# A fourth staging buffer, and other orders of work at the start, in the middle and at the end of a graph-attention and expert kernel

### What does this kernel compute?

```python
def _L0_xattn_ref(h, adj_raw, Wq, Wk, gamma_raw):   # N = 512, H = 4, TOP_K_RATIO = 0.3
    ...
    sim = jnp.einsum('bhnd,bhmd->bnm', Q, K) / (jnp.sqrt(jnp.float32(d)) * H)
    k = max(1, int(n * TOP_K_RATIO))
    topk_vals = jax.lax.top_k(sim, k)[0]
    threshold = topk_vals[:, :, -1:]
    sparse_mask = (sim >= threshold).astype(sim.dtype)
    A_learned = jax.nn.sigmoid(sim) * sparse_mask
    A_learned = (A_learned + jnp.swapaxes(A_learned, -1, -2)) * 0.5
    gamma = jax.nn.sigmoid(gamma_raw)
    return (1.0 - gamma) * adj_raw + gamma * A_learned

def weight_quant(w):
    scale = 1.0 / jnp.maximum(jnp.mean(jnp.abs(w)), EPS)
    return jnp.clip(jnp.round(w * scale), -1.0, 1.0) / scale

def activation_quant(x):
    scale = 127.0 / jnp.maximum(jnp.max(jnp.abs(x), axis=-1, keepdims=True), EPS)
    return jnp.clip(jnp.round(x * scale), -128.0, 127.0) / scale

def expert_ffn(x, gw, uw, dw):   # bitlinear quantises both of its operands
    gate = bitlinear(x, gw)
    up = bitlinear(x, uw)
    activated = up * jnp.square(jax.nn.relu(gate))
    return bitlinear(activated, dw)
...
x = x + _L0_xattn_ref(ctx_512, _layernorm(x, axis=-1), L0_xattn_Wq, L0_xattn_Wk, L0_xattn_gamma_raw)
x = x + _L0_ffn_ref(_layernorm(x, axis=-1), ...)   # softmax router, top 2 of 8 experts
```

### Which lines change?

- Four staging buffers for loads instead of three; still three output buffers (OUTS). The expert matrix that stays in the fourth buffer's place waits until that buffer was read.
- At the start the loads of x come before those of the weights, similarities use four PSUM banks instead of two, and matrix 0's magnitude follows the last similarity. The variances of x and of the similarities get separate inverse square roots, the latter (it only places the search's interval) with two Newton steps instead of three and without the copy.
- Magnitudes 21 to 23 move behind the adjacency: 21 follows the last x1 rows, 22 and 23 follow the quantised rows. Rounding of 22 and 23 and their clips go to VectorE, after the token table.
- The last batch's maxima and minima of x1 are taken tile by tile, beside its statistics. The router's first three operations precede the quantisation coefficients.
- Rows are clipped and stored batch by batch, batches 0 and 1 after the ranks, 2 and 3 after the one-hot matrices. Buffers of the one-hot stage move from the arena to the output buffers.
- The constants by tile are made later, between roundings. The down product of the tile before the last goes ahead of the last one's transposes.

```diff
     NW = E * MATS
-    STAGES = 3
+    STAGES = 4
+    OUTS = 3
+    PER_ROUND = 3
     ROWS_AHEAD = 4
...
         stage_at = (EXPERTS_IN * MATS - 2 * STAGES) * WLEN
-        stage = [arena_w[:, stage_at + 2 * s * WLEN:stage_at + 2 * (s + 1) * WLEN].bitcast(F32) for s in range(STAGES)]
+        own_at = [stage_at + 2 * WLEN * ((s + 1) % STAGES) for s in range(STAGES)]
+        stage = [arena_w[:, at:at + 2 * WLEN].bitcast(F32) for at in own_at]
         slot_w = arena_w[:, :]
...
         row_weight = [carve(1) for _ in range(2)]
-        slots = carve(3 * PAIRED).bitcast(I32).rearrange("p (n s) -> p n s", n=3)
-        tile_of = carve(PAIRED // 2).bitcast(BF16)
-        place_in = carve(PAIRED // 2).bitcast(BF16)
-        token_parts = carve(2 * TILES).rearrange("p (n i) -> p n i", n=2)
+        beside_rt = w_out[0][:, 2 * 14 * TT * E:].bitcast(F32)
+        slots = beside_rt[:, 0:3 * PAIRED].bitcast(I32).rearrange("p (n s) -> p n s", n=3)
+        tile_of = beside_rt[:, 3 * PAIRED:3 * PAIRED + PAIRED // 2].bitcast(BF16)
+        place_in = beside_rt[:, 4 * PAIRED:4 * PAIRED + PAIRED // 2].bitcast(BF16)
+        token_parts = beside_rt[:, 5 * PAIRED:5 * PAIRED + 2 * TILES].rearrange("p (n i) -> p n i", n=2)
         sq_sb = [carve(512) for _ in range(2)]
...
         sequence = [(e, m) for e in list(range(FIRST_KEPT, E)) + list(range(FIRST_KEPT)) for m in range(MATS)]
-        together = [(n,) for n in range(STAGES * COUNTS + 1)] + [(13, 14), (15, 16), (17, 18), (19, 20), (21, 22, 23)]
+        stage_of = [n % STAGES for n in range(20)] + [0, 1, 2, 0]
+        turn_of = [stage_of[:n].count(stage_of[n]) for n in range(NW)]
+        IN_SLOT = STAGES - 1
+        together = [(n,) for n in range(PER_ROUND * COUNTS + 1)] + [(13, 14), (15, 16), (17, 18), (19, 20), (21, 22, 23)]
         assert sum(together, ()) == tuple(range(NW)) and KEPT == 18
...
-            return w_out[n % STAGES][:, :] if n < KEPT else slot_of_matrix(*sequence[n]).bitcast(I16)
+            return w_out[n % OUTS][:, :] if n < KEPT else slot_of_matrix(*sequence[n]).bitcast(I16)
...
-            return w_out[n % STAGES][:, :].bitcast(BF16) if n < KEPT else slot_of_matrix(*sequence[n])
+            return w_out[n % OUTS][:, :].bitcast(BF16) if n < KEPT else slot_of_matrix(*sequence[n])
...
-            if STAGES <= n < KEPT:
-                eng.wait_ge(s_kept[n % STAGES], 16 * (n // STAGES))
+            if OUTS <= n < KEPT:
+                eng.wait_ge(s_kept[n % OUTS], 16 * (n // OUTS))
             if n >= KEPT:
...
                     eng.wait_ge(s_adj, last + RT)
+                else:
+                    eng.wait_ge(s_w8[IN_SLOT], stage_of.count(IN_SLOT))
...
             def load_weights(n):
-                (e, m), s = sequence[n], n % STAGES
-                if n >= STAGES:
-                    sp.wait_ge(s_w8[s], n // STAGES)
+                (e, m), s = sequence[n], stage_of[n]
+                if turn_of[n]:
+                    sp.wait_ge(s_w8[s], turn_of[n])
                 sp.dma_start(stage[s], weights_dram[m][e]).then_inc(s_w_in[s], 16)
...
             load_x(0)
-            load_x(1)
             load_ctx(2)
             load_ctx(3)
+            load_x(1)
+            load_x(2)
             load_weights(0)
-            load_x(2)
+            load_x(3)
             load_weights(1)
-            load_x(3)
             for n in range(2, NW):
...
-            sp.wait_ge(s_rows_made, 1)
             for b in range(B):
+                sp.wait_ge(s_rows_made, b + 1)
                 sp.dma_start(rows_dram[b * N:(b + 1) * N, :].rearrange("(t p) r -> p t r", p=P),
...
                 n = sequence.index((e, m))
-                sp.wait_ge(s_kept[n % STAGES], 16 * (n // STAGES) + 16)
+                sp.wait_ge(s_kept[n % OUTS], 16 * (n // OUTS) + 16)
                 return n
...
                         i = RT * b + t
-                        if i >= 2:
-                            pe.wait_ge(s_sim_copied, i - 1)
-                        nc.tensor.matmul(bank[4 + t % 2][:, :], q_sb[u][:, t * P:(t + 1) * P], k_sb[u],
+                        if i >= RT:
+                            pe.wait_ge(s_sim_copied, i - RT + 1)
+                        elif t == 2:
+                            pe.wait_ge(s_router_c, 1)
+                        nc.tensor.matmul(bank[4 + t][:, :], q_sb[u][:, t * P:(t + 1) * P], k_sb[u],
                                          start=True, stop=True).then_inc(s_sim, 1)
-            for g in range(STAGES * COUNTS + 1):
+            for g in range(PER_ROUND * COUNTS + 1):
                 weight_sums(g)
...
             logits(TT - 1)
-            weight_sums(group(21))
...
             last.then_inc(s_places, 1)
+            weight_sums(group(21))
...
             down(i - 2, 0, expert(i - 2))
+            down(i - 1, 1, expert(i - 1))
             act_T(i, 0)
-            down(i - 1, 1, expert(i - 1))
             down(i, 0, expert(i))
...
-                act.wait_ge(s_w_in[n % STAGES], 16 * (n // STAGES) + 16)
+                act.wait_ge(s_w_in[stage_of[n]], 16 * turn_of[n] + 16)
                 if n:
                     act.wait_ge(s_abs, n)
-                nc.scalar.activation(w_junk[:, :], stage[n % STAGES], ACT.Abs,
+                nc.scalar.activation(w_junk[:, :], stage[stage_of[n]], ACT.Abs,
                                      accum_out=abs_part[:, n:n + 1]).then_inc(s_abs, 1)
...
                 act.wait_ge(s_wscale, group(n) + 1)
-                nc.scalar.activation(rounded_int(n), stage[n % STAGES], ACT.Copy,
-                                     scale=wscale[:, n:n + 1]).then_inc(s_w8[n % STAGES], 1)
+                nc.scalar.activation(rounded_int(n), stage[stage_of[n]], ACT.Copy,
+                                     scale=wscale[:, n:n + 1]).then_inc(s_w8[stage_of[n]], 1)
...
                     act.wait_ge(s_sim, RT * b + t + 1)
-                    nc.scalar.mul(sim[:, RT * b + t, :], bank[4 + t % 2][:, :], SIM_SCALE).then_inc(s_sim_copied, 1)
+                    nc.scalar.mul(sim[:, RT * b + t, :], bank[4 + t][:, :], SIM_SCALE).then_inc(s_sim_copied, 1)
...
                 similarities(2 * pair)
-                if pair:
-                    magnitude(0)
                 similarities(2 * pair + 1)
+            magnitude(0)
             magnitude(1)
             for j in range(COUNTS):
-                rounded(STAGES * j)
-                for n in range(STAGES * j + 2, STAGES * j + 5):
+                rounded(PER_ROUND * j)
+                for n in range(PER_ROUND * j + 2, PER_ROUND * j + 5):
                     magnitude(n)
...
                 rounded(14 + 2 * b)
-                magnitude(15 + 2 * b)
-                magnitude(16 + 2 * b)
+                if b < B - 1:
+                    magnitude(15 + 2 * b)
+                    magnitude(16 + 2 * b)
             nc.scalar.activation(g_rest_exp[:, :], g_sig[:, :], ACT.Exp)
             x1_rows(B - 1)
-            magnitude(23)
+            magnitude(21)
             act.wait_ge(s_rmax, 1)
...
                                      scale=q_scale[:, i:i + 1]).then_inc(s_quant, 1)
-            for n in together[group(21)]:
-                rounded(n)
+            magnitude(22)
+            magnitude(23)
+            rounded(21)
...
             scale_y(i - 2, 0)
+            scale_y(i - 1, 1)
             copy_T(i, 0)
-            scale_y(i - 1, 1)
             scale_y(i, 0)
...
-            def inverse_roots(g):
-
-                v, y, t, bits = (nw[:, n, g, :] for n in range(4))
-                chain.note(V.tensor_scalar(nw[:, 0, 0, :], var[:, 0, :], EPS, None, ALU.add))
-                if g.stop > 1:
-                    chain.note(V.tensor_copy(nw[:, 0, 1, :], var[:, 1, :]))
-                chain.settle()
+            def inverse_roots(q, added, steps):
+
+                v, y, t, bits = (nw[:, n, q, :] for n in range(4))
+                chain(V.tensor_scalar(v, var[:, q, :], added, None, ALU.add))
                 chain(V.tensor_scalar(bits.bitcast(I32), v.bitcast(I32), 1, None, ALU.logical_shift_right))
                 chain(V.tensor_scalar(y.bitcast(I32), bits.bitcast(I32), -1.0, float(0x5F3759DF), ALU.mult, ALU.add))
-                for r in range(3):
+                for r in range(steps):
                     chain(V.tensor_tensor(t, y, y, ALU.mult))
...
                     chain(V.tensor_scalar(t, t, -0.5, 1.5, ALU.mult, ALU.add))
-                    chain(V.tensor_tensor(rstd[:, g, :] if r == 2 else y, y, t, ALU.mult))
+                    chain(V.tensor_tensor(rstd[:, q, :] if r == steps - 1 else y, y, t, ALU.mult))
...
                 dve.wait_ge(s_wscale, group(n) + 1)
-                V.tensor_scalar(rounded_int(n), stage[n % STAGES], wscale[:, n:n + 1], 1.0,
-                                ALU.mult, ALU.min).then_inc(s_w8[n % STAGES], 1)
+                V.tensor_scalar(rounded_int(n), stage[stage_of[n]], wscale[:, n:n + 1], 1.0,
+                                ALU.mult, ALU.min).then_inc(s_w8[stage_of[n]], 1)
```

(122 more changed lines are left out.)

### What does the profiler show before the change?

The page is one execution under the profiler, slowest core; times in us unless marked ns, Lnnn a source line. Parts: engine busy times, 40 slices in busy tenths (PEclk is TensorE's granted clock), DMA queues, the critical chain, the costliest instruction groups (busy, mean ns, idle before and its releaser), DMA issues.

```text
span 549.8 us, 7749 instructions
## 1 busy us (share of the span) xinstructions
PE 357.6 (65%) x1914; PEld 200.8 (37%) x1940; DVE 434.4 (79%) x1020; ACT 362.0 (66%) x426; POOL 129.3 (24%) x118
## 2 busy tenths in 40 slices
PE   5940000000549696962048999999969999999970
PEld 2310000000236473762033455545425555555430
DVE  6769996997988989559776888888757888888840
ACT  2686457466955867776655787776647778778740
POOL 6000100000010000000032335444444545454321
PEclk9975555555687887965558999999989999999986
DMA  7957999999699875830519876757756454535333
GB/s 251 399 229 275 371 359 434 407 392 389 275 371 384 315 267 205 312 134 1 156 33 337 260 209 140 192 100 225 208 113 143 73 88 62 85 59 77 40 39 38
DMA packets 24659, 116.10 MB, mean 211 GB/s; under 512 B 2928, under 2 KB 5232, under 8 KB 17712
## 3 DMA queue, kind: packets, MB, share of 16 engines
q1 hardware_dynamic: 12288, 76.74, 37.6%
q0 software_dynamic: 10224, 34.71, 26.1%
q10 hardware_dynamic: 2112, 4.19, 2.0%
HBM read 79.81 MB, written 35.83 MB: 210 GB/s over the span
## 4 chain that ended last, share of the span: by engine, by line
PE 40%; DVE 23%; issue 12%; ACT 11%; DMA 8%; POOL 3%; POOLq 0%; DVEq 0%; SPq 0%; ACTq 0%
PE bank L656 17%; PE bank L676 8%; DVE arena L1007 6%; ACT w_junk L720 4%; DVE w_out L936 3%; PE bank L554 3%; DMA rounded_weights<-w_out 3%; PE bank L539 3%; DVE w_out L942 2%; PE bank L666 2%; ACT arena L805 2%; DMA out<-arena,tile_tokens 2%; POOL arena L484 2%; DMA arena_w<-upT_in 2%; PE bank L577 2%
## 5 line engine op out<-in xcount | busy, mean ns | idle before, releaser
L656 PE MATMUL bank<-arena_w,arena 128*128 x610 | 143.3, 385 | 4.3 <-DVE arena L1282 1.8
L720 ACT ACTIVATE w_junk<-arena_w 128x4096 int8<-128x4096 f32 x24 | 86.7, 3614 | 37.5 <-DMA arena_w<-upT_in 17.3
L492 POOL DMA_INDIRECT out<-arena,tile_tokens x39 | 68.2, 1750 | 128.9 <-DMA out<-arena,tile_tokens 109.7
L656 PEld LDWEIGHTS bank<-arena_w,arena 128*128 128x128 bf16 x624 | 60.4, 99 | 71.1 <-issue 8.9
L523 PE MATMUL bank<-abs_part,ones_f 128*128 128x1 f32 (+2 forms) x36 | 9.9, 343 | 108.3 <-ACT w_junk L720 77.5
L1282 DVE TENSOR_TENSOR arena<-bank,arena 128x512 f32<-128x512 f32 x78 | 53.6, 687 | 27.7 <-ACT arena L818 27.6
L676 PE MATMUL bank<-arena_w,arena 128*128 x300 | 72.6, 386 | 1.1 <-issue 0.5
L814 ACT ACTIVATE arena<-bank 128x512 f32<-128x512 f32 x78 | 46.6, 598 | 40.2 <-PE bank L656 40.2
L484 POOL DMA_INDIRECT arena<-token_rows,tile_tokens x39 | 41.4, 1063 | 99.2 <-DVEq L1254 77.4
L475 POOL DMA_DIRECT2D rounded_weights<-w_out x18 | 10.5, 584 | 184.1 <-DVE w_out L942 183.9
L818 ACT ACTIVATE arena<-arena 128x512 f32<-128x512 f32 x78 | 49.2, 631 | 2.5
(11 more groups left out here) (217 smaller groups left out, 599.6 us busy)
## 6 DMA issues: line engine op xcount, KB each, us to landing
rounded_weights<-w_out POOLq DMA_DIRECT2D x18, 1024.0 KB, 11.2
arena_w<-gateT_in SPq DMA_DIRECT2D x8, 2048.0 KB, 8.2
arena_w<-upT_in SPq DMA_DIRECT2D x8, 2048.0 KB, 11.1
arena_w<-downT_in SPq DMA_DIRECT2D x8, 2048.0 KB, 11.8
arena_w<-rounded_weights SPq DMA_DIRECT2D x12, 1024.0 KB, 7.8
arena_w<-rounded_weights SPq DMA_DIRECT2D x12, 512.0 KB, 6.5
arena<-x_in SPq DMA_DIRECT2D x4, 1024.0 KB, 9.3
out<-arena ACTq DMA_DIRECT2D x4, 1024.0 KB, 6.0
```

The costliest lines, as they stand in the source:

```text
L492: pool.indirect_dma_start(sums[:, :], bass.IndirectOffsetOnAxis(ap=tile_tokens[:, i:i + 1], axis=0), y_sb[i % 2], None, compute_op=ALU.add ...
L656: last = nc.tensor.matmul(bank[2 * hf + m][:, :], xT[par][:, k, :], slot_w[:, bass.ds(at + (m * WLEN + k * I + hf * 512), 512)], start=(k ...
L720: nc.scalar.activation(w_junk[:, :], stage[n % STAGES], ACT.Abs, accum_out=abs_part[:, n:n + 1]).then_inc(s_abs, 1)
```

### How fast was the old version?

| what | value |
|---|---|
| median of 3 runs | 553.68 us (547.85 to 556.16) |
| profiled execution: time, span | 551.67 us, 549.8 us |
| PE busy | 357.6 us (65%) |
| DVE busy | 434.4 us (79%) |
| ACT busy | 362.0 us (66%) |
| DMA share, 60 to 140 us | 0.99 to 1.00 |
| PE busy in 330 to 400 us | 68.37 of 70 us |
| PE busy in 240 to 280 us | 15.04 of 40 us |
| granted TensorE clock, 240 to 280 us | 0.50 |

### What happened to the run time?

Faster: a run takes 4.0% less time than it did.

The changed kernel takes 527.12 us (median of 4 runs, 522.97 to 533.56) against 551.9 us before (median of 4): the ratio is 0.9601, with a 95% interval of 0.9542 to 0.966. By the medians it is 24.8 us faster, by the ratio 4.0%, about 22 us: the ratio and its interval are taken from the fast executions alone, the medians from all. The profiled execution after took 524.02 us with a span of 522.3 us, the one before 551.67 us with a span of 549.8 us, so the pair of traces differs by a little more, 27.5 us, than the medians do.

A forecast was written before the change was run, and what follows sets the result against it. VectorE was taken to pace the search, ScalarE the adjacency, then a serial middle, and TensorE the 39 expert tiles. Terms 5 + 2 + 13 - 2 + 3 = 21 us off 553.7 gave 532.5 us, range 524 to 544.

The forecast's parts named there:

- the start: Ahead of the first tile: shorter interval arithmetic and the later first abs sum give about 2 us.
- the fourth buffer: Ahead of the first tile: one more load starts early, removing most of an 8.74 us weight-load wait; counted as 5 us.
- the middle: Serial routing work between adjacency and expert tiles: earlier x1 rows, router and ranks start the gather 13 us earlier.
- late rounding: Rounding of matrices 22 and 23 moves to VectorE behind the gather, which gives back 2 us.
- the tail: End of the kernel: reordering the last tiles' down product and transposes makes the last scatter-add about 3 us earlier.
- the tile stage: The 39 expert tiles: bound by TensorE, whose work per tile does not change, so no gain there.
- The last x1 rows: Last batch on ScalarE: without abs sums ahead of its four x1 tiles, the last comes about 7 us earlier.
- Router and ranks: Middle: per-tile maxima and minima and the router ahead of quantisation bring it about 4 us forward; ranks skip the fourth clip.
- The strongest way to the other side: Search: a fourth load lengthens output stores, VectorE waits; with late rounding, most middle gain goes: about 546 us (within 2%: 0.20).

### Why the prediction held, and which terms were mis-sized

The prediction was 532.5 us, 21 us less than 553.7, from terms for the start (2), the fourth buffer (5), the middle (13, less 2 for late rounding) and the tail (3). Measured were 527.12 us, 24.8 us less than 551.9. **The main cause** is idle time taken off one serial chain ahead of the first tile: the first gather of routed rows starts 21.5 us earlier (mean of two traces each), and the end of the kernel adds 2.8 us. The largest single part is the fourth staging buffer: with three buffers and all else changed the kernel took 534.63 us against 527.12, and the gather started 8.1 us later. With two of the weights' sums of magnitudes (abs sums, 3.8 us each on ScalarE) put back ahead of the last batch's x1 rows it took 533.04 us (gather 5.8 us later), with the middle put back to its old order 533.83 us (gather 4.8 us later). With the old start the gather was 1.0 us later. Together these make 19.7 of the 21.5 us. Each was undone by itself in one trace, so how far they add up was not tested, and the rest is not assigned by a run. By the marks the gain is 8.0 us up to the sigmoids of batch 1, which are ScalarE's first work on the second of the four batches once the threshold search is over (predicted 2 + 5), 13.5 from there to the first gather (13), 0.9 back up to the first tile's reduction (2), 2.8 at the tail (3), and 4.2 in the tile stage (0).

- **The fourth buffer, predicted 5 us, measured about 8 at the first gather and 6 to 7.5 in the time.** This is the term that failed in size. The step was "I count 5, as the queues are nearly full from 60 to 140 us". Full queues in that stretch do not limit the gain, because the lead is made ahead of it: up to 60 us the changed kernel moves 20.6 MB, the same with three buffers 18.1 MB, and one matrix is 2.1 MB. After the search the wait was moreover one of order: the load of matrix 16 could be issued only when VectorE had rounded matrix 13, at 150.83 us, and then took 8.74 us; with four buffers it needs only the rounding of matrix 12, which ScalarE begins at 132.87 us, and goes out at 136.60. No run separates the larger lead from this earlier release. ScalarE's waits for weights from 40 to 165 us fall from 17.3 + 16.1 + 3.7 = 37.1 us to 5.3 us. With three buffers and all else changed they are 17.5 + 16.2 + 3.8 = 37.5 us again. Only 8 of the 32 us are time saved, since during the search VectorE sets the pace and ScalarE waits for it instead:

Waits of ScalarE, 40 to 165 us, before (who waited for what: us in total, times, longest):

```profile
ACT w_junk L720 <- DMA arena_w<-upT_in: 17.3, 5, 6.1
ACT w_junk L720 <- DMA arena_w<-gateT_in: 16.1, 4, 5.2
ACT w_out L727 <- DVE wscale L930: 7.1, 3, 4.9
ACT w_junk L720 <- DMA arena_w<-downT_in: 3.7, 3, 2.0
```

And after:

```profile
ACT w_out L738 <- DVE wscale L939: 34.2, 6, 10.4
ACT w_junk L731 <- DMA arena_w<-upT_in: 5.3, 4, 3.2
```

- **The start, predicted 2 us, measured about 1 at most.** Putting three of x's four loads ahead of the weights' and taking a Newton step away moved the first count from 45.8 to between 44.1 and 45.8 us in five traces; with the old start put back it was 45.41. The gather then came 1.0 us later, about as far as two traces of the changed kernel differ (1.1 us), and the time was 525.72 us, not longer. The term counted the shorter chain of small operations in full, although the place where it ends varies by 1.7 us from run to run.
- **The last x1 rows, predicted 7 us earlier without the abs sums in front of them; 7.5 measured, in part by luck.** The last of them starts at 240.96 and 243.99 us before and 226.41 and 227.59 after, 15.5 us earlier, of which 8.0 stand already at the sigmoids of batch 1. ScalarE's first row of the batch gains the full 7.6 us of the two sums against the sigmoids of batch 3 (25.6 us before, 18.0 after), but the last row only 5.8, since TensorE now ends its adjacency products of this batch at 224.40 us, after the first row has started, and the four rows spread from 3.4 to 5.2 us. The other 1.7 us come from batches 1 and 2, and the prediction had no term for them: they take 48.8 us before and 47.2 after, where TensorE's mean granted clock in batch 1 was 0.82 before and 0.93 after. With the fourth buffer taken away it was 0.85; why it differs stays open. With the two sums alone put back the last row came 4.3 us later, in a trace that was itself 1.4 us quicker in batches 1 and 2, at a granted clock of 0.98 in batch 1. ScalarE's last row before:

```profile
240.96 0.71 ACT L760 ACTIVATE arena<-bank,b 128x512 f32<-128x512 f32 x1
```

- **Router and ranks, predicted about 4 for the router, and the clips' wait gone, for which 2 are left of the middle's 13; the sum is right, the second term is a balance.** From the last x1 row to the router 4.1 us are gained, and from the choice to the ranks 5.3 (7.2 us before, 1.9 after). The coefficients that now stand between router and choice give 1.5 back, and from the ranks to the gather another 1.9 go (15.2 us before, 17.1 after), neither of which I had counted. 5.3 - 1.5 - 1.9 is 1.9 us.
- **Late rounding, predicted to give 2 us back; no cost is seen.** With rounding and clips of two matrices in front of it, VectorE still takes the first product at 273.22 us, when ScalarE has just squared it (272.56 + 0.63). The first tile's reduction is 20.6 us earlier where the gather is 21.5, but most of these 0.9 us are TensorE's: the first tile's 16 products took from 268.30 to 273.77 us, where those of the kernel before took from 288.60 to 293.42 us. The granted clock is 0.50 (1.2 GHz) for the first 3.7 us of them in the changed kernel and for the first 2.9 us before, and 1.00 (2.4 GHz) after that.
- **A new wait that I did not see.** Tokens are ready at 260.03 us, but the gather waits for the store of the last rows, which are clipped from 254.10 us on, until 260.46 and starts at 261.31; before, it started 0.33 us after the token table. That gives back about 0.9 us, half of the 1.9 between ranks and gather. The chain of waits after (start, duration, what):

```profile
255.43 5.03 DMA token_rows<-arena
```

- **The tail, predicted 3 us; right.** From the last reduction to the last scatter-add it takes 14.6 and 14.8 us in the two traces with the old order, 11.7 to 12.1 in the six with the new one. The last tiles' order is all that differs there: one operation moved ahead on TensorE (a down product) and one on ScalarE (its scaling).
- **The strongest way to the other side did not come.** It was that a fourth load in flight lengthens the stores of the output buffers. From 40 to 140 us the stores took 11.2 and 11.0 us from issue to landing (median) in two traces before, 9.3 and 10.7 after, and VectorE waited 3.8 and 5.0 us for them before, 4.7 and 5.5 after. From 40 to 165 us in the second trace after, ScalarE too waits 13.5 us for them, and 20.3 for VectorE; in the first it is 34.2 for VectorE alone. The sum is nearly the same (33.8) and the sigmoids of batch 1 come within 1.1 us, so these waits lie where ScalarE does not set the pace.
- **The tile stage, predicted unchanged.** It is 4.2 us shorter in the mean of two traces each (229.8 and 225.6 us), but four varied kernels with the changed kernel's loop took 226.8 to 231.5. Whether this is chance stays open; it is why the traces differ by 27.6 us at the last scatter-add, and the single parts by less.

### What carries over to other kernels?

Size an extra load buffer by what it lets in while the queues are not yet full and by which release the awaited load hangs on, not by the queues' share in the steady stretch; and count only the waits that fall where the waiting engine sets the pace, here 8 of 32 us. Before a serial middle, look for work that stands in front of the last batch on the engine that everyone waits for: moving it behind cost nothing here, as a later wait hid it. Compare at least two traces of each kernel by marks, since a single pair here held 4 to 5 us that varies between executions of the same code.

### What did the runs show of the hardware?

Scatter-adds of 128 rows by indirect DMA, each waiting for the one before, follow each other at 4.9 to 5.4 us at best, and tiles need 5.85 us, so there is under 1 us of slack in each. Each load of 2 x 1 MB that falls in between goes with a stretched interval of 6.7 to 11.2 us, in all eight traces. This is in line with the Trainium skill, page "DMA: Bandwidth & Descriptors", section "Issuing engines are not separate DMA queues", which says that DMAs of all issuing engines run on the same 16 DMA engines and interleave; how much it costs depends on the moment. In the first trace of the kernel before a load issued 0.86 us after a scatter-add was followed by intervals of 11.16 and 5.11 us and 4.9 us of waiting on TensorE (392 to 408 us); in that of the changed kernel one issued 2.12 us after it by 5.30 and 7.93 us and 0.8 us of waiting (376 to 392 us); in the second of the kernel before one issued 3.39 us after it by 5.22 and 9.73 us. So the cost is no simple function of that distance, and that the moment of issue is the cause was not tested by itself.
